# Mamba block and mixture-of-experts feed-forward: the second feed-forward layer in f32 instead of three f16 products

### What is the reference?

```python
xn = layernorm(x, ln_g, ln_b)
abel = gelu(xn @ aw1 + ab1) @ aw2 + ab2            # 256 -> 1024 -> 256
logits = xn @ gate_w + gate_b
w_full = softmax over the top 2 of 6 logits
h  = gelu(einsum('bsd,edh->besh', xn, ew1) + eb1)  # six experts, 256 -> 512
eo = einsum('besh,ehd->besd', h, ew2) + eb2        # 512 -> 256
nonabel = rotate(einsum('bse,besd->bsd', w_full, eo), expm(gens))   # four rotations
gate = sigmoid(concat(abel, nonabel) @ gc_w + gc_b)
x + gb * (h_in + abel * (1 - gate) + nonabel * gate)
```

### Which lines change?

Gelu is computed once, into f32. The second layer multiplies the f32 hidden values by f32 weights, one matmul for each block of 128 hidden rows where there were three. The second-layer weights are loaded by DMA straight to their f32 places, unscaled; eight pieces (those of the first layer) still go through staging, in other slots. The low parts of hidden values, the scaling of eb2 and the 1/64 in the evictions go. The hidden buffer, in f32, has the bytes that the two f16 halves had. The first layer is as before.

```diff
-    PIECES = 2 * NJ
+    PIECES = NJ
-        wah = sb("wah", [P, MA, D1], f16)
-        wal = sb("wal", [P, MA, D1], f16)
-        weh = sb("weh", [P, NE * ME, D], f16)
-        wel = sb("wel", [P, NE * ME, D], f16)
+        wa = sb("wa", [P, MA, D1])
+        we = sb("we", [P, NE * ME, D])
-        PIECE_SLOTS = [-4, -3] + list(range(1, 9)) + list(range(10, NS))
+        PIECE_SLOTS = [1, 3, 5, 7, 10, 12, 14, 16]
...
# sync: loads
-                load_piece(0)
-                load_piece(1)
+                for e in range(2):
+                    ld(s_ld_wa[e], wa[:, e * ME:(e + 1) * ME, 0:D], a["L0_ffn_aw2"][e * H:(e + 1) * H, :]...)
...
+                load_piece(0)
+                load_piece(1)
                 for j in range(2, PIECES):
                     sp.wait_ge(s_hi, j - 1)
-                    wait_low_pieces(sp, j - 1)
+                    sp.wait_ge(s_lo, j - 1)
                     load_piece(j)
+                    e = j - 2
+                    ld(s_ld_we[e], we[:, e * ME:(e + 1) * ME, :], a["L0_ffn_ew2"][e]...)
...
# GpSimd
-                j = hidden_at(m, q)
-                if j is not None and not low_by_v(m, 2 * j):
-                    hidden_low(m, 2 * j)
...
-                if j is not None and not low_by_v(m, 2 * j + 1):
-                    hidden_low(m, 2 * j + 1)
...
# TensorE, second(m, o, ...)
                     pe.wait_ge(s_gelu, PAIRS * m + 2 * j0 + nk // 2)
-                    for kk in range(nk):
-                        for wpart in (hi_w, lo_w):
-                            M(bank, hs(hidh, kk), wpart[:, w0 + kk, :], start=(kk == 0 and wpart is hi_w), stop=False)
-                if part != 0:
-                    wait_lows(pe, m, 2 * j0 + nk // 2)
-                    for kk in range(nk):
-                        last = M(bank, hs(hidl, kk), hi_w[:, w0 + kk, :], start=False, stop=(kk == nk - 1))
+                for kk in kks:
+                    last = M(bank, hidden_t[:, (j0 + kk // ME) % 4, kk % ME, t * P:(t + 1) * P], w[:, w0 + kk, :],
+                             start=(kk == 0), stop=(kk == nk - 1))
...
# ScalarE, pieces and gelus
-                    if not low_piece_by_v(j):
-                        A(stage(j), stage(j), ACT.Copy, scale=WS).then_inc(s_ws, 1)
-                        act.wait_ge(s_ws, low_pieces(j + 1, False))
-                    A(piece_target(j)[0], stage(j), ACT.Copy, scale=WS if low_piece_by_v(j) else 1.0).then_inc(s_hi, 1)
+                    A(stage(j), stage(j), ACT.Copy, scale=WS).then_inc(s_ws, 1)
+                    act.wait_ge(s_ws, j + 1)
+                    A(piece_target(j)[0], stage(j), ACT.Copy).then_inc(s_hi, 1)
...
-                    A(full[:, p % FULL, tile, :], src, ACT.Gelu, bias=b1[:, h:h + 1], scale=1.0 / WS)
-                    last = A(hidh[:, j % 4, 2 * half + tile, :], src, ACT.Gelu, bias=b1[:, h:h + 1], scale=1.0 / WS)
+                    last = A(hidden_t[:, j % 4, 2 * half + tile, :], src, ACT.Gelu, bias=b1[:, h:h + 1], scale=1.0 / WS)
...
# VectorE: evictions lose the 1/64; the column sums of aw2 are reduced straight into wa;
# the low parts of pieces 0 and 1 and of half of the last chunk's hidden values go
-                    V_.scalar_tensor_tensor(ab[:, o, :], out_tile(o), 1.0 / WS, ab2_bc[:], ALU.mult, ALU.add)\
-                        .then_inc(s_eo_ev, 1)
+                    V_.tensor_tensor(ab[:, o, :], out_tile(o), ab2_bc[:], ALU.add).then_inc(s_eo_ev, 1)
```

More of the change, by code:

```diff
@@ L36, in build_adaln_mamba_moe @@
     SUMS = 3
-    FULL = 3
     WS = 64.0
@@ L96, in build_adaln_mamba_moe @@
         warm = sb("warm", [P, 1])
-        aw_col = sb("aw_col", [P, MA, 1])
         rows = sb("rows", [P, 5, D])
@@ L104, in build_adaln_mamba_moe @@
         xin = sb("xin", [P, NT, D])
-        stg = sb("stg", [P, 2, 4, D])
+        stg = sb("stg", [P, 2, KD, H])
         res = sb("res", [P, NT, D])
@@ L123, in build_adaln_mamba_moe @@
         hid = sb("hid", [P, 8, 512])
-        hidh, hidl = [hid[:, 4 * i:4 * i + 4, :].rearrange("p a c -> p (a c)").bitcast(f16)
-                      .rearrange("p (j m c) -> p j m c", j=4, m=ME) for i in range(2)]
-        full = sb("full", [P, FULL, 2, CH])
+        hidden_t = hid[:].rearrange("p a c -> p (a c)").rearrange("p (j m c) -> p j m c", j=4, m=ME)
+        rtmp = sb("rtmp", [P, 3, 2, CH])
         exq = sb("exq", [P, 4, 512])
@@ L154, in build_adaln_mamba_moe @@
         s_ld_mod2 = sem("s_ld_mod2"); s_ld_ffn = sem("s_ld_ffn"); s_ld_g1 = sem("s_ld_g1"); s_ld_gens = [sem(f"s_ld_gens{i}") for i in range(NROT)]
-        s_ld_eb2 = sem("s_ld_eb2"); s_ld_stage = [sem(f"s_ld_stage{i}") for i in range(2)]
+        s_ld_eb2 = sem("s_ld_eb2"); s_ld_wa = [sem(f"s_ld_wa{i}") for i in range(2)]; s_ld_we = [sem(f"s_ld_we{i}") for i in range(NE)]
+        s_ld_stage = [sem(f"s_ld_stage{i}") for i in range(2)]
         s_const = sem("s_const")
@@ L158, in build_adaln_mamba_moe @@
         s_row_pe = sem("s_row_pe"); s_row_v = sem("s_row_v"); s_par_v = sem("s_par_v"); s_par_a = sem("s_par_a")
-        s_ws = sem("s_ws"); s_hi = sem("s_hi"); s_lo = sem("s_lo"); s_lo_v = sem("s_lo_v")
+        s_ws = sem("s_ws"); s_hi = sem("s_hi"); s_lo = sem("s_lo")
         s_ex_pe = sem("s_ex_pe"); s_ex_v = sem("s_ex_v"); s_ex_a = sem("s_ex_a"); s_ex_q = sem("s_ex_q")
@@ L177, in build_adaln_mamba_moe @@
         s_wt_pe = sem("s_wt_pe"); s_wt = sem("s_wt"); s_n_pe = sem("s_n_pe"); s_na = sem("s_na")
-        s_hid = sem("s_hid"); s_gelu = sem("s_gelu"); s_hlo_v = sem("s_hlo_v"); s_hlo_p = sem("s_hlo_p")
+        s_hid = sem("s_hid"); s_gelu = sem("s_gelu")
         s_eo = sem("s_eo"); s_eo_ev = sem("s_eo_ev")
@@ L283, in out_tile @@
             return ep[e % 2][:, t * D:(t + 1) * D]
[L285 to L297, removed]
-        PIECE_SLOTS = [-4, -3] + list(range(1, 9)) + list(range(10, NS))
-        assert len(PIECE_SLOTS) == PIECES == len(PIECE)
+        PIECE_SLOTS = [1, 3, 5, 7, 10, 12, 14, 16]
+        assert len(PIECE_SLOTS) == PIECES
         def pieces_at(slot):
             return [j for j, at_slot in enumerate(PIECE_SLOTS) if at_slot == slot]
[L304 to L315, removed]
-        def piece_target(j):
[L318 to L323, removed]
+        def piece_target(j):
+            return [t[:, :, j * H:(j + 1) * H] for t in (w1h, w1l)]
         def stage(j):
-            s = stg[:, j % 2, :, :]
-            return s if PIECE[j][0] else s.rearrange("p t d -> p (t d)").rearrange("p (k c) -> p k c", k=KD)
+            return stg[:, j % 2, :, :]
         def place(g):
@@ L353, in build_adaln_mamba_moe @@
         cTs = ring[:, 3, 0, 128:128 + KD].unsqueeze(2)
-        mrow = full[:, 0:2, :, :].rearrange("p a r c -> p (a r) c")
-        sign = full[:, 2, :, :]
+        mrow = rtmp[:, 0:2, :, :].rearrange("p a r c -> p (a r) c")
+        sign = rtmp[:, 2, :, :]
         mtmp = xnT[:, :, :]
@@ L386, in load_piece @@
             def load_piece(j):
[L387 to L391, removed]
+                src = a["L0_ffn_aw1"][:, j * H:(j + 1) * H] if j < MA // ME else a["L0_ffn_ew1"][j - 2]
                 ld(s_ld_stage[j % 2], stage(j), src.rearrange("(k p) n -> p k n", p=P))
@@ L412, in _ @@
                 ld(s_ld_attn, d_skip[:, :, 0], colk(a["L0_attn_D"]))
-                load_piece(0)
-                load_piece(1)
+                for e in range(2):
+                    ld(s_ld_wa[e], wa[:, e * ME:(e + 1) * ME, 0:D], a["L0_ffn_aw2"][e * H:(e + 1) * H, :].rearrange("(k p) n -> p k n", p=P))
                 ld(s_ld_g1, g1_bc, a["L0_ffn_gc_w"][0:D, :].rearrange("d o -> (d o)").partition_broadcast(P))
@@ L429, in _ @@
                 ld(s_ld_eb2, eb2r[:], a["L0_ffn_eb2"])
+                load_piece(0)
+                load_piece(1)
                 for j in range(2, PIECES):
                     sp.wait_ge(s_hi, j - 1)
-                    wait_low_pieces(sp, j - 1)
+                    sp.wait_ge(s_lo, j - 1)
                     load_piece(j)
+                    e = j - 2
+                    ld(s_ld_we[e], we[:, e * ME:(e + 1) * ME, :], a["L0_ffn_ew2"][e].rearrange("(k p) n -> p k n", p=P))
             for c in range(NC):
@@ L488, in row @@
                 return rows[:, r:r + 1, :].to_broadcast([P, NT, D])
[L490 to L495, removed]
             def conv_sums(f, n):
@@ L556, in _ @@
                     G.tensor_tensor(h1l[:, f % 2, :, :], th[:], h1h[:, f % 2, :, :], ALU.subtract).then_inc(s_h1l, 1)
-                if j is not None and not low_by_v(m, 2 * j + 1):
-                    hidden_low(m, 2 * j + 1)
                 for pj in pieces_at(slot):
-                    if low_piece_by_v(pj):
-                        continue
                     g.wait_ge(s_hi, pj + 1)
@@ L718, in small @@
                     pe.wait_ge(s_wt, c + 1)
-                    pe.wait_ge(s_par_a, 4)
+                    pe.wait_ge(s_ld_eb2, 16)
                     for t in range(NT):
@@ L747, in hidden @@
                 if m == 0 and half == 0:
```

(67 more changed lines are left out.)

### What does the profiler show before the change?

How to read it: one execution, slowest core, us unless ns; L and a number is a source line. 1 busy time by engine, 2 the same in 40 slices (tenths; PEclk the granted TensorE clock), 3 DMA queues, 4 the chain that set the end, 5 groups by cost and what they waited for, 6 DMA issues and landing times. The chain is left out here.

```text
span 477.3 us, 7256 instructions; the slowest of 8 cores (467.3 to 477.3 us)
## 1 busy us (share of the span) xinstructions
PE 375.0 (79%) x2416; PEld 298.3 (63%) x2416; DVE 345.9 (72%) x607; ACT 306.8 (64%) x704; POOL 250.8 (53%) x241
## 2 busy tenths in 40 slices
PE   3379646678799678999878997596797997898992
PEld 3248535556677456877656785475576876677781
DVE  2168999935767887889799978987999976433232
ACT  1336845679997495998478689668187581383821
POOL 2014252766579554848865565677367693123200
PEclk9999886789788786888777699989899999799997
DMA  6985120223131000000000000000000000000000
GB/s 155 269 170 88 51 83 6 89 78 99 45 89 45 0 0 2 1 1 1 1 3 0 1 2 1 22 1 1 1 1 2 23 2 1 0 2 23 0 1 23
DMA packets 21825, 16.52 MB, mean 35 GB/s; under 512 B 9622, under 2 KB 18972, under 8 KB 21788
## 3 DMA queue, kind: packets, MB, share of 16 engines
q1 hardware_dynamic: 19340, 13.96, 11.1%
q10 hardware_dynamic: 2448, 2.10, 1.4%
HBM read 15.00 MB, written 1.05 MB: 34 GB/s over the span
## 5 line engine op out<-in xcount | busy, mean ns | idle before, releaser
L759 PE MATMUL hp<-xn,w1h 128*128 128x256 f16 x512 | 96.3, 300 | 10.6 <-issue 8.1
L552 POOL TENSOR_TENSOR y<-y,ring 128x512 f32<-128x512 f32 x63 | 80.8, 1282 | 40.5 <-DVE ring L1374 40.2
L494 POOL TENSOR_TENSOR hid<-full,hid 128x512 f16<-128x512 f32 x56 | 66.0, 1181 | 62.3 <-ACT hid L1011 61.8
L1010 ACT ACTIVATE full<-hp,b 128x256 f32<-128x256 f32 x128 | 61.3, 479 | 49.7 <-PE hp L759 48.6
L1368 DVE TENSOR_TENSOR_SCAN ring<-ring,state,u_bank 128x256 f32<-128x256 f32 x96 | 68.2, 735 | 4.7 <-issue 0.4
L759 PEld LDWEIGHTS hp<-xn,w1h 128*128 128x128 f16 x512 | 52.8, 108 | 27.5 <-issue 9.6
L1011 ACT ACTIVATE hid<-hp,b 128x256 f16<-128x256 f32 x128 | 61.5, 480 | 0.0
L1362 DVE TENSOR_TENSOR u_bank<-dtx,bc_bank 128x512 f32<-128x512 f32 x64 | 44.1, 689 | 17.1 <-PE bc_bank L644 17.0
L911 ACT ACTIVATE ring<-dts,neg_a 128x256 f32<-128x256 f32 x128 | 54.9, 496 | 1.6
L759 PE MATMUL hp<-xn,w1l 128*128 128x256 f16 x256 | 54.8, 300 | 0.0
L780 PE MATMUL ep<-weh,hid 128*128 128x256 f16 x192 | 48.2, 288 | 3.7 <-DVE na L1272 3.7
(11 more groups left out here) (243 smaller groups left out, 800.1 us busy)
## 6 DMA issues: line engine op xcount, KB each, us to landing
stg<-in_L_ffn_ew_dram SPq DMA_DIRECT2D x12, 512.0 KB, 3.8
stg<-in_L_ffn_aw_dram SPq DMA_DIRECT2D x4, 512.0 KB, 8.5
xr<-in_L_attn_x_dram SPq DMA_DIRECT2D x4, 256.0 KB, 8.7
ring<-in_L_wmod_dram SPq DMA_DIRECT2D x1, 1024.0 KB, 9.5
out_dram<-nr SPq DMA_DIRECT2D x4, 256.0 KB, 2.5
ring<-in_L_wmod_dram SPq DMA_DIRECT2D x1, 512.0 KB, 4.6
ring<-in_L_attn_W_in_dram SPq DMA_DIRECT2D x1, 512.0 KB, 7.1
hid<-in_L_ffn_gens_dram ACTq DMA_DIRECT2D x2, 256.0 KB, 7.4
```

Of the source, the lines that this page charges most:

```text
L494: G.tensor_tensor(hidl[:, j % 4, mm, :], full[:, p % FULL, :, :], hidh[:, j % 4, mm, :], ALU.subtract).then_inc(s_hlo_p, 1)
L552: G.tensor_tensor(y[:, sc % 2, :, :], y[:, sc % 2, :, :], product(i), ALU.add).then_inc(s_y, 1)
L759: last = M(o, wpart[:, k, ms], xpart[:, k, :], start=(i == 0), stop=(i == 5))
L1010: A(full[:, p % FULL, tile, :], src, ACT.Gelu, bias=b1[:, h:h + 1], scale=1.0 / WS)
```

### How fast was the old version?

| what | value |
|---|---|
| median of the runs | 477.9 us |
| the profiled execution: its own time | 478.9 us |
| its span (slowest core; cores 467.3 to 477.3 us) | 477.3 us |
| busy PE / PEld / DVE / ACT / POOL | 375.0 / 298.3 / 345.9 / 306.8 / 250.8 us |
| ACT, the gelu into f32 (L1010), x128 | 61.3 us, mean 479 ns |
| ACT, the gelu into f16 (L1011), x128 | 61.5 us, mean 480 ns |
| POOL, low part of the hidden values (L494), x56 | 66.0 us, mean 1181 ns |

### Did it help?

Change in run time: -5.1%.

The kernel after the change took 461.5 us (median of 11 runs, 451.61 to 490.17) against 476.8 us before (10 runs). In many executions of the new kernel the cores of one die hold a mean granted clock near 0.90 instead of 0.95, and the ratio of 0.9485 (95% interval 0.9425 to 0.9544) is formed from those in which none does, 451.6 to 454.3 us. The profiled execution took 454.3 us, with a span of 452.2 us on its slowest core. I had forecast 487 us; the time fell instead. A second series of the same kernel gave a ratio of 0.967, 0.958 to 0.976, so what follows leans on stages, core by core.

The account below looks back on a forecast made before the run. It took TensorE and VectorE together to bound the scan steps, and TensorE alone the end. Scan 12, end plus 5, staging minus 8 summed to plus 9 us, so 487 us, range 472 to 501.

Parts of the forecast that it names:

- An f32 block of 128 hidden rows costs 0.435 us where three f16 products cost 0.327: Second-layer matmuls on TensorE: 0.108 us more for each block, 64 blocks in each of four chunks, 27.6 us at full clock.
- I put 12 us on the path: Scan steps: of 19 to 24 us more matmul time, 12 us lengthen the kernel after idle time and shorter waits.
- free a little of VectorE's: Scan steps: shorter waits for ScalarE and GpSimd free a little VectorE idle time, counted within the net 12 us.
- VectorE's 54 of 63 us: Scan steps, between 227 and 290 us: VectorE, like TensorE, is busy 54 of 63 us, so both bound the kernel.
- are not the last to be waited for: Scan steps: ScalarE and GpSimd, which the change relieves most, are not the last waited for; no separate size given.
- The end: 8.5 us more of matmuls, 3 us less of waits: After the last scan step: 8.5 us more matmuls, some 3 us less gelu and low-part waits, plus 5 us.
- The staging: 7 us: First stage: six pieces less take about 7 of 12.7 us off the span, and 1 to 2 us ahead of it.
- The rival sentence, 464 us if hand-overs pace the slots: Hand-overs, not TensorE, pace slots; removed gelu and low parts shorten each, near 464 us; faster by over 2%: chance 0.13.

### Why was the prediction wrong?

The forecast was 487 us, 472 to 501, slower; the kernel took 461.5 us in the median, and 451.6 to 454.3 us where no die held a lower clock, a ratio of 0.9485. The main cause of the gain is that the low parts of the hidden values left GpSimd, together with the second gelu that left ScalarE. With the f16 products kept and only those two taken from the kernel before (the low part then missing from the result), the ratio was already 0.942; with both put back into the kernel after, it was 1.012. In scan steps 32 to 63 the two removals gave 14.1 us (155.5 to 141.4), and 13.8 us between two cores at nearly the same granted clock. Putting back the low parts alone lengthened those steps from 141.1 to 152.5 us, of which 6.5 us are left at the same clock (145.9 to 152.4).

The steps of the forecast, one by one:

- **An f32 block of 128 hidden rows costs 0.435 us where three f16 products cost 0.327.** Right: 64 records, 32 f32 matmuls, took 13.83 us, 0.432 us each; eight outputs of four blocks in f16 take 10.48 us, 0.3275 us each. The Trainium skill's page "FP8 and Floating Point Precision" says in its section "TensorE Precision Notes" that a true f32 product makes four passes through the array; four passes of 256 columns at 2.4 GHz are an estimate of 0.427 us, and the trace agrees with 0.432.
- **"I put 12 us on the path" of the scan steps**, as the net of more matmul time and shorter waits. This is the step that failed: steps 32 to 63 alone got 14.4 us shorter. The matmul part was far below 12 us: the steps took 141.4 us with f16 products and 141.1 us with f32, and at one clock of 0.92 the f32 form cost 4.3 us (141.6 to 145.9). With the second gelu and the low parts gone TensorE was busy for 55.95 us of the 64.5 us of steps 48 to 63; the f32 form raised that to 58.59 of 63.9. VectorE fills 93 to 94% of that stretch in both, so most of TensorE's extra work went into its idle time.
- **Shorter waits "free a little of VectorE's" idle time**, the other part of the same 12 us. The sign was right and the size was not: the two removals took 14.1 us off steps 32 to 63 (155.5 to 141.4). I had read VectorE's 54 of 63 us as work. Part of it was VectorE held up inside its own instructions: a comparison of 72 elements, 0.23 us long, took 1.19 to 1.30 us beside a GpSimd instruction. VectorE's busy time fell by 31.5 us, with about 8 us of instructions removed. When the subtraction was put back it rose by 22.7 us, 5.5 of them its own low parts. This is not the whole path, though: a memset in the subtraction's place took most of the hold-up away and left most of the lost time.
- **GpSimd and ScalarE "are not the last to be waited for".** True of most of the time that VectorE waits by the profile, and still no proof that taking work from GpSimd is worth nothing: the hold-up stands in no list of waits, and GpSimd's longer queue cost time by itself.
- **The end: 8.5 us more of matmuls, 3 us less of waits.** The f32 form cost 10.1 us (83.5 to 93.6), near the forecast. The relief was 9.6 us (93.1 to 83.5), three times what I gave it, and the two cancelled. (Five cores of the kernel before had a clock of 0.81 during one block of hidden matmuls; on the other three the end took 90.1 to 91.9 us and the relief was 6.6 to 8.4 us.) I had counted single gelus on the chain. A second gelu for each tile slows every pair: put back alone it stretched the hidden matmuls of eight pairs from 10.48 to 12.20 us and the end by 5.4 us on a core without a fall of the clock, 6.6 us in the median.
- **The staging: 7 us.** It gave 4.0 us in steps 0 to 16 (91.8 to 87.8); the kernel with the old staging and without the second gelu and the low parts kept 91.5 us there. Ahead of step 0 the kernel gained 2.1 us, where 1 to 2 were forecast.

The rival sentence, 464 us if hand-overs pace the slots, had the outcome but only part of the mechanism. A GpSimd memset of 1.05 us in the subtraction's place, with the same waits, leaves the hand-overs and takes away the reads of SBUF. Steps 32 to 63 then took 147.4 us in the median instead of 152.5, but on cores at the same granted clock only 1.0 to 2.8 us less (152.9 to 151.9, 151.7 to 148.9). So of the 6.5 us that the subtraction costs at an equal clock the smaller part is shown to be its reads. The rest is its queue and the waits for it together, and no run parted them: which wait carries it stays open, and so does why the clock fell.

The granted clock rose from 0.861-0.923 to 0.944-0.957, but it did not make the main part of the gain: f16 products with both removals ran at 0.878 to 0.932 and took as long in steps 32 to 63, and at one clock there, 0.91 to 0.92, the removals gave 13.8 us.

### What carries over to other kernels?

Before costing a change by which engine is busy, compare the longest and the shortest instance of the same small VectorE instruction: if some are five times as long and end with a GpSimd instruction, VectorE's busy time is in part GpSimd's, though no wait names it. That time is not all won back when the hold-up goes; here 6.6 to 7.3 us less of busy time shortened the steps by 1.0 to 2.8 us. An exchange that adds matmul time and removes eviction and GpSimd work is to be priced stage by stage, here 0 to 4 against 14 us in the scan and 10 against 10 us behind it. And a stage is compared between two kernels at the same granted clock of that stage, not at the mean of the whole run. Where TensorE alone is left, the f32 product is the dearer one, 13.83 against 10.48 us for eight outputs; a kernel with a single gelu and a cheaper second layer at the end would be the next to try, and no run here has one that keeps the low part.

### What did the runs show of the hardware?

- A small VectorE instruction with two inputs in SBUF was held up by a GpSimd instruction that reads SBUF (72 elements: 0.23 us alone, 1.30 us beside a GpSimd addition), and the profile counts the time as busy. Beside a GpSimd memset of 1.05 us the same instruction stayed at 0.23 us. The Trainium skill's page "SBUF — State Buffer", section "Who interferes with whom", states this as a rule: a VectorE instruction with two SBUF inputs contends with a GpSimd instruction that reads SBUF, and not with one that only writes it. The trace agrees.
- The memset was not free for VectorE: its busy time over the kernel was 324.6 us against 314.4, 5.5 us of it the low parts that it did itself. Part of the rest is in the normalisation with one streamed input (`xin`, 128x256), whose mean rose on this core from 680 ns to 892 ns. The trace of core 7 shows one pair of them, 2.94 us long where each takes 0.4 us alone. The second of them outlasted the GpSimd addition that ended at 220.17 and ended at 221.30, about 0.15 us after the first memset of the last row (221.15), so here an instruction that only writes held VectorE up:

```profile
217.86 1.05 POOL L473 MEMSET fillb<- 128x1140 f32 x1
218.37 2.94 DVE L1046 TENSOR_SCALAR xin<-xr,mv_f,rs_f 128x256 f32<-128x256 f32 x2
218.86 1.31 POOL L532 TENSOR_TENSOR y<-y,ring 128x512 f32<-128x512 f32 x1
220.11 2.23 POOL L473 MEMSET fillb<- 128x1140 f32 x2
```

- With unchanged code the granted clock of a core was 0.89 to 0.90 or 0.94 to 0.96, by die, and steps 16 to 32 took 80 to 83 or 72 to 75 us with it, while steps 48 to 63 took 64 to 66 us on every core. In steps 32 to 63 together the cores with a clock of 0.92 to 0.94 there took 144.0 to 146.0 us and those with 0.98 took 141.0 us.
